# Clip behind a transposition, transposed reciprocals ahead of the sums of values, final sums in place, with new places for all work

### What is the reference?

```python
# layer 0
x = x + xattn0(layernorm(x), ctx, mask)          # 8 heads of 64
x = x + attn0(layernorm(x))                      # 16 heads of 16, rotated, low-rank keys and values
x = x + ffn0(layernorm(x))
# layer 1
x = x + xattn1(layernorm(x), ctx)                # 16 heads of 16
x = x + attn1(layernorm(x))                      # gated: square(relu(q k / n)) @ v * gate
x = x + ffn1(layernorm(x))                       # 160 experts, 8 per row, and a shared one

def ffn0(x):
    ...
    gamma = max(abs(xn))
    xq = clip(xn * 128 / gamma, -128 + 1e-5, 128 - 1e-5)
    return (xq @ ternary(weight)) * (gamma * beta / 128)

def xattn1(x, context):
    q, k, v = x @ Wq.T + bq, context @ Wk.T + bk, context @ Wv.T + bv   # 16 heads of 16
    attn = softmax(q k^T / 4)
    return (attn @ v) @ Wo.T + bo

def ffn1(x):
    probs = sigmoid(x @ router_w.T + expert_bias)
    top_w, top_idx = top_k(probs, 8)
    top_w = 2.5 * top_w / (sum(top_w) + 1e-9)
    routed = sum over the 8 experts e of top_w * (silu(x @ w_gate[e].T) @ w_down[e].T)
    return routed + silu(x @ w_gate_shared.T) @ w_down_shared.T
```

### What does the change do?

The clip of stage_c is made on VectorE as the transposed rows are read from PSUM, so the separate clip into `xq` ahead of the transposition and the copy on ScalarE behind it are gone. In mix, the four transposes of the reciprocals stand ahead of the sums of values in the program, and get a place ahead of them. Nearly all places of phases 1 and 2 are new, and so is the order of the engines' instructions. The results of the expert pages go through a ring of 12 buffers, where it was 8. In the final sums, the last of the eight steps writes into X and not into y, no sum waits for the store of an earlier one, and the last tile's rows are loaded in two halves.

```diff
         def stage_c(i):
             z = i % 2
-            yield -14.62
-            C.wait(dve, "xqT", i - 1)
-            C.done(i, "dve", dve.tensor_scalar(xq[:, :], XN[:, i, :], sc[:, 5:6], sc[:, 6:7], ALU.min, ALU.max), "xq")
-            yield -446.24
-            C.wait(pe, "xq", i)
+            yield 131.54
             C.wait(pe, "qx", i - 1)
             D.wait(pe, "norm", i - 2)
             for c in range(2):
-                last = pe.transpose(bank[4][:, c * P:(c + 1) * P], xq[:, c * P:(c + 1) * P], ident[:, :])
+                last = pe.transpose(bank[4][:, c * P:(c + 1) * P], XN[:, i, c * P:(c + 1) * P], ident[:, :])
             C.done(i, "pe", last, "xqT")
-            yield -551.00
-            C.wait(act, "xqT", i)
-            C.wait(act, "yc", i - 1)
-            C.done(i, "act", act.copy(xqT[:, :, :], halves(bank[4])), "xqTe")
-            yield -9.95
+            yield 135.57
+            C.wait(dve, "xqT", i)
+            C.wait(dve, "yc", i - 1)
+            C.done(i, "dve", dve.tensor_scalar(xqT[:, :, :], halves(bank[4]), sc[:, 5:6], sc[:, 6:7], ALU.min, ALU.max), "xqTe")
+            yield 142.54
             C.wait(pe, "xqTe", i)
             for c in range(2):
                 last = pe.matmul(bank[4][:, DIM:512], xqT[:, c, :], tern[:, c, :], start=(c == 0), stop=(c == 1))
             C.done(i, "pe", last, "yc")
...
-            yield (24.94, 36.21, 36.94, 31.26, 48.39, 51.63, 65.74, 53.44)[u]
+            yield (161.78, 161.28, 161.07, 163.97, 168.75, 169.00, 192.86, 170.02)[u]
             D.wait(dve, f"s{m}", i)
             D.wait(dve, f"e{u}", i - 1)
...
-            yield (42.33, 39.74, 59.15, 53.82, 68.78, 70.33, 71.94, 71.94)[u]
+            yield (187.67, 162.00, 194.66, 169.27, 200.15, 189.54, 205.24, 196.98)[u]
             D.wait(pe, f"e{u}", i)
...
-            yield (-543.65, -962.56, -1100.29, -621.84, 19.94, -663.48, -964.60, 65.99)[u]
+            yield (196.45, 168.22, 195.16, 182.33, 203.51, 197.43, 207.47, 203.11)[u]
             eng, en, copy = (act, "act", act.copy) if u % 2 or u == 0 else (dve, "dve", dve.tensor_copy)
             D.wait(eng, f"pT{u}", i)
...
-            yield 74.32
+            yield 204.98
+            D.wait(pe, ("recx0", "recx1"), i)
+            D.wait(pe, "pT7e", i)
+            for m in range(2):
+                for b in range(2):
+                    last = pe.transpose(bank[5][:, (2 * m + b) * P:(2 * m + b + 1) * P], recx[:, m, b, :], ident[:, :])
+            D.done(i, "pe", last, "recT")
+            yield 210.31
             D.wait(pe, "pT6e", i)
             D.wait(pe, "pT7e", i)
             for m in range(2):
@@ -457,18 +459,11 @@
                             last = pe.matmul(bank[4][32 * hp:32 * hp + 32, at:at + P], vv[z][:, q, 32 * u:32 * u + 32],
                                              pT[:, u, q * P:(q + 1) * P], start=(kc == 0), stop=(kc == 1))
             D.done(i, "pe", last, "pv")
-            yield 55.25
-            D.wait(pe, ("recx0", "recx1"), i)
-            D.wait(pe, "pT7e", i)
-            for m in range(2):
-                for b in range(2):
-                    last = pe.transpose(bank[5][:, (2 * m + b) * P:(2 * m + b + 1) * P], recx[:, m, b, :], ident[:, :])
-            D.done(i, "pe", last, "recT")
-            yield -53.71
+            yield 210.32
             D.wait(act, "recT", i)
             D.wait(act, "norm", i - 1)
             D.done(i, "act", act.copy(recT[:, :], bank[5][:, :]), "recTe")
-            yield 78.25
+            yield 210.82
             D.wait(dve, "pv", i)
             D.wait(dve, "recTe", i)
             D.done(i, "dve", dve.tensor_tensor(both[:, :], bank[4][:, :], recT[:, :], ALU.mult), "norm")
...
-            yield 66.99
+            yield 196.97
             D.wait(dve, "yp", j)
...
-            yield -497.57
+            yield 212.05
             E.wait(dve, "xnT", j - 1)
...
-            yield 59.58
+            yield 222.30
             E.wait(dve, "xc", j)
...
-            yield -994.55
+            yield 226.39
             E.wait(pool, "x5", j - 1)
             E.done(j, "pool", pool.tensor_tensor(xbE[:, :], x4[:, :], bout[:, :], ALU.add), "xbE")
-            yield -134.89
+            yield 223.12
             E.wait(pe, "xn", j)
...
-            yield 24.54
+            yield 225.83
             E.wait(act, "xnT", j)
...
-            yield -692.86
+            yield 233.13
             E.wait(pe, "xT", j)
...
-        period = 67.39
-        parts = [(1224.78, first_weights()), (1159.43, common_in()), (1170.47, common_turn()), (1174.94, common_up()), (1180.55, common_down()), (1194.81, common_out())]
+        period = 59.06
+        parts = [(1243.34, first_weights()), (1177.75, common_in()), (1194.64, common_turn()), (1198.21, common_up()), (1203.73, common_down()), (1338.17, common_out())]
...
-    DOUBLES = 16
+    DOUBLES, RESULTS = 16, 12
     ex, pT, xw, slot_id, w, xgT, h, s_rows, s_todo, s_w = rings
     ph = ExitStack()
     with ph:
         xg = ph.enter_context(nc.sbuf_tensor("xg", [P, DOUBLES, 2, WIDE], F32))
-        y = ph.enter_context(nc.sbuf_tensor("y", [P, DEEP, DIM], F32))
+        y = ph.enter_context(nc.sbuf_tensor("y", [P, RESULTS, DIM], F32))
...
+            n = b % RESULTS
+            if b >= RESULTS:
+                dve.wait_ge(s_y[n], b // RESULTS * 16)
+            D.done("dve", dve.tensor_copy(y[:, n, :], bk[:, 0:DIM]))
             D.wait(pool, "dve", b)
             who = xg[:, b // 2 % DOUBLES, b % 2, DIM:DIM + 1].bitcast(U32)
-            pool.indirect_dma_start(out=y_d, out_offset=bass.IndirectOffsetOnAxis(ap=who, axis=0), in_=y[:, z, :],
-                                    in_offset=None, bounds_check=last_pair, oob_is_err=False).then_inc(s_y[z], 16)
+            pool.indirect_dma_start(out=y_d, out_offset=bass.IndirectOffsetOnAxis(ap=who, axis=0), in_=y[:, n, :],
+                                    in_offset=None, bounds_check=last_pair, oob_is_err=False).then_inc(s_y[n], 16)
...
             queue = act if t < RING and t % 2 else sp
-            queue.dma_start(g[t % RING], mine[t]).then_inc(s_row[t % RING], 16)
+            if t < TILES - 1:
+                queue.dma_start(g[t % RING], mine[t]).then_inc(s_row[t % RING], 16)
+            else:
+                queue.dma_start(g[t % RING][:, 0:TOPK // 2, :], mine[t][:, 0:TOPK // 2, :]).then_inc(s_row[t % RING], 16)
+                queue.dma_start(g[t % RING][:, TOPK // 2:TOPK, :], mine[t][:, TOPK // 2:TOPK, :]).then_inc(s_late, 16)
...
+                if t == TILES - 1 and k == TOPK // 2:
+                    pe.wait_ge(s_late, 16)
...
-                        if i >= 4:
-                            dve.wait_ge(s_o[(i + z) % 4], i // 4 * 16)
+                        if i:
+                            dve.wait_ge(s_sum[z], i // 2 * TOPK)
                         prev = X[:, t, :]
                     else:
                         dve.wait_ge(s_sum[z], i // 2 * TOPK + k)
-                        prev = y[:, 2 * ((i + z) % 4) + (k - 1) % 2, :]
-                    dve.scalar_tensor_tensor(out=y[:, 2 * ((i + z) % 4) + k % 2, :], in0=g[t % RING][:, k, :], scalar=wts[:, t, k:k + 1], in1=prev,
+                        prev = y[:, 2 * z + (k - 1) % 2, :]
+                    into = X[:, t, :] if k == TOPK - 1 else y[:, 2 * z + k % 2, :]
+                    dve.scalar_tensor_tensor(out=into, in0=g[t % RING][:, k, :], scalar=wts[:, t, k:k + 1], in1=prev,
                                              op0=ALU.mult, op1=ALU.add).then_inc(s_sum[z], 1)
...
-                act.dma_start(outs[t], X[:, t, :]).then_inc(s_out, 16)
             else:
                 act.wait_ge(s_sum[n % 2], (n // 2 + 1) * TOPK)
-                act.dma_start(outs[t], y[:, 2 * (n % 4) + (TOPK - 1) % 2, :]).then_inc(s_o[n % 4], 16)
-        for z in range(4):
-            sp.wait_ge(s_o[z], 16 * len(pairs[z::4]))
-        sp.wait_ge(s_out, 16 * len(diags))
+            act.dma_start(outs[t], X[:, t, :]).then_inc(s_out, 16)
+        sp.wait_ge(s_out, 16 * TILES)
...
-        period = 32.89
-        parts = [(529.61, keys_values(0, banks_free)), (40.00, clearing()), (-49.39, rotate()), (76.89, prepare())]
+        period = 34.25
+        parts = [(467.91, keys_values(0, banks_free)), (40.00, clearing()), (41.72, rotate()), (37.04, prepare())]
```

More of the change, by code:

```diff
@@ L171, in keys_values @@
         z = i % 2
-        yield -154.37
+        yield 5.96
         G.wait(sp, "v3", i - 2)
         sp.dma_start(cT[z][:, :, :], a["ctx2"][i]).then_inc(s_ctx[z], 16)
-        yield 19.88
+        yield 144.95
         pe.wait_ge(s_ctx[z], (i // 2 + 1) * 16)
@@ L186, in keys_values @@
         for m in range(2):
-            yield (32.58, -25.29)[m]
+            yield (168.53, 169.89)[m]
             G.wait(act, f"k{m}", i)
@@ L339, in stage_c @@
             C.done(i, "pe", last, "yc")
-            yield -2.75
+            yield 143.99
             C.wait(dve, "yc", i)
@@ L346, in stage_c @@
             mean_var(C, i, stC, x3[:, :], "var")
```

(111 more changed lines are left out.)

124 lines of the change are left out of this document (60 added, 64 removed).

### What does the profiler show before the change?

How to read it: one execution, slowest core, us unless ns; L and a number is a source line. 1 busy time by engine, 2 the same in 40 slices (tenths; PEclk the granted TensorE clock), 3 DMA queues, 4 the chain that set the end, 5 groups by cost and what they waited for, 6 DMA issues and landing times. The chain is left out here.

```text
span 1479.2 us, 32597 instructions
## 1 busy us (share of the span) xinstructions
PE 1318.7 (89%) x10661; PEld 984.3 (67%) x10661; DVE 1002.6 (68%) x2905; ACT 634.8 (43%) x1926; POOL 615.6 (42%) x797
## 2 busy tenths in 40 slices
PE   7999999999998689898989898987899899899936
PEld 4666666666665466666666666665788888798825
DVE  3776576666665368777778777774687777765636
ACT  3454454455353365566655566552222222143200
POOL 1001101100100125555555556554577777777730
PEclk9999999999998799999999999997999999999969
DMA  9634244342500001111111211112899999998857
GB/s 292 192 109 140 97 138 136 113 152 86 177 2 1 29 15 50 67 57 64 57 49 50 67 53 67 43 60 79 292 348 306 315 298 302 310 305 267 265 224 318
DMA packets 153260, 221.57 MB, mean 150 GB/s; under 512 B 23773, under 2 KB 111100, under 8 KB 151048
## 3 DMA queue, kind: packets, MB, share of 16 engines
q1 hardware_dynamic: 53768, 97.83, 20.8%
q10 hardware_dynamic: 79456, 86.96, 17.7%
q0 software_dynamic: 19872, 34.71, 6.5%
HBM read 161.16 MB, written 99.61 MB: 176 GB/s over the span
## 5 line engine op out<-in xcount | busy, mean ns | idle before, releaser
L902 POOL DMA_INDIRECT y_d<-y,xg x286 | 279.3, 977 | 97.5 <-issue 65.0
L895 PE MATMUL bank<-pTC,ex 128*128 128x256 f32 x572 | 178.6, 394 | 24.4 <-DVE y L899 21.3
L889 ACT ACTIVATE ex<-bank 128x128 f32<-128x128 f32 x286 | 79.2, 277 | 275.2 <-PE bank L885 261.1
L885 PEld LDWEIGHTS bank<-ex,pTC 128*128 128x128 f32 x1144 | 173.7, 193 | 17.6 <-DMA pTC<-in_wexp 2.5
L899 DVE COPY y<-bank 128x256 f32<-128x256 f32 x286 | 121.0, 423 | 88.1 <-DMA y_d<-y,xg 75.0
L885 PE MATMUL bank<-ex,pTC 128*128 128x128 f32 x1144 | 176.0, 277 | 0.7 <-DMA pTC<-in_wexp 0.4
L712 POOL DMA_INDIRECT xs_d<-xw,slot_id x128 | 126.8, 991 | 42.5 <-issue 36.7
L877 DVE COPY ex<-bank 128x256 f32<-128x256 f32 x286 | 119.3, 417 | 19.2 <-PE bank L873 17.8
L411 ACT ACTIVATE ex<-bank,nmC 128x256 f32<-128x256 f32 x256 | 120.4, 490 | 9.1 <-DVE nmC L405 9.1
L873 PE MATMUL bank<-ident,xg 128*128 128x128 f32 x572 | 110.4, 275 | 6.6 <-DMA xg<-xs_d 6.6
L895 PEld LDWEIGHTS bank<-pTC,ex 128*128 128x128 f32 x572 | 86.7, 192 | 40.0 <-ACT ex L889 28.2
(11 more groups left out here) (303 smaller groups left out, 2915.0 us busy)
## 6 DMA issues: line engine op xcount, KB each, us to landing
pTC<-in_wexp SPq DMA_DIRECT2D x286, 256.0 KB
xs_d<-zeros ACTq DMA_DIRECT2D x16, 2448.0 KB, 10.4
xg<-xs_d ACTq DMA_DIRECT2D x143, 272.0 KB, 4.6
cT<-in_ctx SPq DMA_DIRECT2D x32, 512.0 KB, 4.1
xg<-y_d SPq DMA_DIRECT2D x6, 1024.0 KB, 12.4
y_d<-y,xg POOLq DMA_INDIRECT x286
ex<-y_d SPq DMA_DIRECT2D x3, 1024.0 KB, 15.5
pTC<-y_d SPq DMA_DIRECT2D x3, 1024.0 KB, 10.3
```

What stands on the lines that cost most here:

```text
L885: last = pe.matmul(bk[:, 0:P], w[z][:, c * P:(c + 1) * P], xgT[z][:, c, :], start=(c == 0), stop=(c == 1))
L889: U.done("act", act.activation(h[z][:, :], bk[:, 0:P], ACT.Silu))
L895: D.done("pe", pe.matmul(bk[:, 0:DIM], h[z][:, :], w[z][:, DIM:2 * DIM], start=True, stop=True))
L902: pool.indirect_dma_start(out=y_d, out_offset=bass.IndirectOffsetOnAxis(ap=who, axis=0), in_=y[:, z, :], in_offset=None, bounds_check=last ...
```

### How fast was the old version?

| | |
|---|---|
| median of 3 runs | 1479.5 us (1479.07 to 1483.92) |
| profiled execution | 1480.51 us, span 1479.2 us |
| TensorE busy, 0 to 530 us | 498.54 us, granted clock 0.97 |
| TensorE busy, 600 to 900 us | 90.57, 89.58 and 90.56 of each 100 us |
| TensorE busy, 1000 to 1060 us | 44.12 us, granted clock 0.80 |
| TensorE busy, 1100 to 1400 us | 91.82, 90.07 and 94.33 of each 100 us |
| DMA share, 1100 to 1400 us | 0.95, 0.93 and 0.91 |
| TensorE busy, 1400 to 1479 us | 41.62 us, granted clock 0.81, DMA share 0.68 |

### What happened to the run time?

The kernel now needs 1.2% less time.

| | before | after |
|---|---|---|
| median | 1479.39 us (6 runs, 1478.51 to 1483.92) | 1462.03 us (6 runs, 1458.11 to 1468.04) |
| ratio, 95% interval | | 0.988 (0.9861 to 0.9899) |
| profiled execution, its span | 1480.51 us, 1479.2 us | 1468.04 us, 1466.7 us |
| first product of phase 2 | 491.4 us | 497.9 us |
| first scatter of the expert stage | 1055.9 us | 1043.8 us |

By the last three rows, phase 1 became 6.5 us longer, phase 2 with its drain 18.6 us shorter (564.5 to 545.9 us), the expert stage 0.8 us longer (365.2 to 366.0 us), and the end behind the last scatter 1.2 us shorter (58.1 to 56.9 us).

A forecast was written before the change was run, and what follows sets the result against it. Phase 2 was taken as bound by TensorE, busy nine tenths of the time and working in one order. 1479.5 - 20 (phase 2) - 5 (end) gave about 1455 us; predicted 1456 us, between 1434 and 1480.

The forecast's parts named there:

- 20 us in phase 2 from three waits of TensorE: Phase 2, 530 to about 1050 us: new places give back 20 of 47.7 us that TensorE waits for bank, rows and copy.
- The two moves count nothing: Phase 2: clip behind the transposition and reciprocals placed ahead gain nothing beyond the 20 us; TensorE's waits there are small.
- Phase 1 is even: Phase 1: the new order taken as even, with 10 us either way.
- The expert stage stays: Expert stage: GpSimd issues 274 scatters in 350 us, 1.277 us each; four more result buffers don't shorten this.
- 5 of the 26 us of waits for stores at the end: End: sums in place remove store waits of 15.56 and 10.40 us; loads of 16 tiles still bound it, so 5 us.

### Why was the prediction right, and where its steps were not?

The change was forecast to take the kernel from 1479.5 to 1456 us, with a range of 1434 to 1480 us, by 20 us in phase 2 and 5 us at the end. It took it to 1462.0 us, a ratio of 0.988 (0.9861 to 0.9899). The main cause is that TensorE waits less in phase 2: its waits from 530 to 1050 us fell from 58.2 to 40.6 us at the same busy time, a tile takes 29.78 us in place of 31.37 us, and this stage with its drain became 18.6 us shorter. Whether the new places (the abstract times that set each engine's order) or the two moves in the code bring this is not settled by the runs; with either move undone a good part of it is lost.

- **20 us in phase 2 from three waits of TensorE.** Right in size: of 47.7 us of waits for an emptied bank, for stage_e's rows and for their copy 0.6 us are left, but other waits grew, for the exponentials above all, so that 17.6 us were saved in sum, and the stage gave 18.6 us. That distance between an operand's making and its use matters was shown in part: with the distance ahead of stage_e's transposes taken away the changed kernel took 1471.7 us, 9.7 us more. But TensorE then waited elsewhere, behind a VectorE that was held up, so a row of waits names a place and not a price. Nor was distance for one chain worth anything by itself: with stage_e from its transposes on, stage_f and the shared expert placed 21.4 later, the kernel before took 1668.2 us, since other chains lost their cover.
- **The two moves count nothing.** The prediction gave all of the 20 us to the new places and nothing to the clip behind the transposition and the reciprocals ahead. This was wrong, and that the size came out all the same is in part luck. At the old places, the moved clip alone took the kernel to 1523.7 us and the transposed reciprocals alone to 1516.3 us, both together to 1563.5 us. At the new places, putting the clip back cost 14.7 us (1476.7 us) and putting the reciprocals back 8.3 us (1470.3 us). These two make 23.0 us, more than the whole gain of 17.4 us: if they add up, the new places without the moves bring nothing. This was not run, and places made for the moves can cost without them, so how the 18.6 us divide stays open. What was overlooked is the engine that the work moves to. VectorE works in order: with the clip at the old places it waits for TensorE's transposes a few steps ahead of the addition that begins stage_e's chain, 1.9 us a tile with the clip alone and 3.0 us with both moves, where it waits 0.6 us in the changed kernel. With the old clip at the new places, ScalarE waits for these transposes and holds up the copy of the values.
- **Phase 1 is even.** It lost 6.5 us in the profiled execution, inside the 10 us that were allowed. The cause is not its new order but the fills of a buffer with zeros, whose place kept its number, 40.00, while that of the first product went from 0.78 to 50.12: three fills went out in the first 33 us, and TensorE waited 9.6 us for a context. With the fills 50 later the kernel took 1449.9 us, 12 us less; with the fills earlier the kernel before took 1488.6 us, 8.6 us more. The Trainium skill says in "DMA: Bandwidth & Descriptors", section "Issuing engines are not separate DMA queues", that transfers started by ScalarE, SyncE and GpSimd run on the same 16 engines and interleave. The trace agrees: fills issued by ScalarE raised the DMA share of the first 60 us from 0.89 to 0.99 and held up loads issued by SyncE, whose queue came to the third context at 58.8 us in place of 38.4 us.
- **The expert stage stays.** Right: 286 scatters took 366.0 us with 12 result buffers and 365.7 us with 8, where it was 365.2 us.
- **5 of the 26 us of waits for stores at the end.** Mis-sized: 1.2 us. The step named the right bound, the loads that read the expert results back, and left out that it has no slack. The DMA engines' share is 1.02 in both kernels here, at 418 to 425 GB/s, so sums that no longer wait for a store wait for a load. With the old end put back into the changed kernel the stretch from the last scatter to the end took 58.1 us against 56.9 us. The Trainium skill gives in "DMA: Bandwidth & Descriptors", section "Specifications", 435 GB/s as the ceiling of the fabric; the trace comes to within 4% of it.

The changed kernel's runs spread over 9.9 us. The time goes with the mean granted clock of the run, 0.956 in the longest run (1468.04 us) and 0.966 in the shortest (1458.11 us), and the profiled execution is that longest one. Why the clock differs from run to run stays open; the kernel before spread over 5.4 us beside it, but over 8.4 us in another group of runs, so a wider spread of the changed kernel is not shown.

### What carries over to other kernels?

When work moves to another engine that works in order, look at what stands behind it in that engine's order: the wait moves with the work, and here a move that removed one step cost 44 us at one set of places and was worth 15 us at another. When the places of one part are shifted, everything that is placed by a number of its own has to be looked at, transfers above all; 16 fills that kept their number cost 12 us. A wait on the chain is worth removing only where the resource behind it has time to spare, which the DMA share of that stretch shows: at a share of 1.02, 26 us of removed waits gave 1.2 us.

### What did the runs show of the hardware?

- TensorE's granted clock (1.00 is the level of 2.4 GHz, a lower number a mean with time at 1.2 GHz) fell where its waits in each tile became longer. In the kernel before, TensorE waits at most 1.0 us at one step in the tiles from 600 to 900 us, and each 100 us there show 0.98 to 1.00. With both moves at the old places it waits 2.9 us for stage_e's rows and 1.3 us for the reciprocals in each of these tiles, and the clock was 0.90 to 0.92; over the whole execution the same products took 1356.3 us in place of 1318.7 us. These 37.6 us are about 45% of the 84 us that the two moves cost there.
- An issue on SyncE's queue is not of fixed length. The first issue of the second group of weights took 3.18 us in the kernel before and 9.65 us in the changed one, while fills were under way. It took 9.91 us in the kernel before with the fills earlier, and 3.10 us in the changed kernel with the fills later. The timeline of this queue in the changed kernel (start us, length us):

```profile
22.89 9.65 SPq L1156 DMA_DIRECT2D wf<-in_wf  x1
```

- GpSimd issued one scatter of 128 rows each 1.28 us, 0.97 us and a gap of 0.30 us; the 286 of them took 365.2 to 367.4 us in all kernels here.
